# Early-fusion block on one core: the order of the state, decay and selection matmuls

**Profile.** The page is one execution under the profiler, slowest core; times in us unless marked ns, Lnnn a source line. Parts: engine busy times, 40 slices in busy tenths (PEclk is TensorE's granted clock), DMA queues, the critical chain, the costliest instruction groups (busy, mean ns, idle before and its releaser), DMA issues.

```text
span 353.6 us, 6180 instructions
## 1 busy us (share of the span) xinstructions
PE 344.6 (97%) x2244; PEld 244.2 (69%) x2244; DVE 274.1 (78%) x596; ACT 163.0 (46%) x296; POOL 24.1 (7%) x35
## 2 busy tenths in 40 slices
PE   6999899999999999999999999999999999999996
PEld 5874766678666876678666876678666876678665
DVE  3999799986999779986999779986999773445212
ACT  4566895207732485207732485207732465033110
POOL 4020200020000200020000200020000200000000
PEclk9999999999999999999999999999999999999999
DMA  7911013001300013001300012001100010001001
GB/s 209 321 26 75 0 26 104 2 1 49 105 16 1 0 62 104 0 0 48 105 14 0 0 62 104 0 0 48 29 0 0 2 39 3 0 0 40 2 0 39
DMA packets 11303, 14.45 MB, mean 41 GB/s; under 512 B 2132, under 2 KB 6936, under 8 KB 11288
## 3 DMA queue, kind: packets, MB, share of 16 engines
q1 hardware_dynamic: 11288, 14.25, 12.7%
HBM read 9.96 MB, written 2.73 MB: 36 GB/s over the span
## 4 chain that ended last, share of the span: by engine, by line
PE 88%; DVE 6%; DMA 2%; POOL 1%; issue 1%; ACT 1%; DVEq 0%; POOLq 0%; SPq 0%
PE psQ L967 25%; PE psQ L968 24%; PE psQ L1011 12%; PE psB L960 6%; PE psA L918 5%; PE psB L918 4%; PE psB L926 3%; PE psA L892 3%; DMA img<-in_x_dram 2%; PE psB L930 2%; PE psA L951 2%; PE psB L968 1%; PE psB L967 1%; DVE edge L579 1%; POOL gray L343 0%
## 5 line engine op out<-in xcount | busy, mean ns | idle before, releaser
L967 PE MATMUL psQ<-r0h,w 128*128 128x333 f16 x512 | 145.9, 304 | 0.0
L968 PE MATMUL psQ<-r0l,w 128*128 128x333 f16 x512 | 145.8, 304 | 0.0
L967 PEld LDWEIGHTS psQ<-r0h,w 128*128 128x128 f16 x512 | 49.5, 97 | 26.7 <-issue 3.7
L968 PEld LDWEIGHTS psQ<-r0l,w 128*128 128x128 f16 x512 | 49.5, 97 | 24.0 <-issue 1.3
L566 DVE SCALAR_TENSOR_TENSOR edge<-gray,taps,edge 128x512 f32<-128x512 f32 x96 | 65.6, 747 | 0.2
L724 DVE SCALAR_TENSOR_TENSOR r1l<-psQ,r1h 128x666 f16<-128x666 f32 x32 | 27.2, 851 | 33.0 <-ACT r1h L452 33.0
L452 ACT ACTIVATE r1h<-psQ 128x666 f16<-128x666 f32 x32 | 23.2, 724 | 61.9 <-PE psQ L968 61.9
L1011 PE MATMUL psQ<-w,r1h 128*128 128x256 f16 (+1 forms) x192 | 42.8, 273 | 0.0
L1011 PE MATMUL psQ<-w,r1l 128*128 128x256 f16 (+1 forms) x192 | 42.8, 272 | 0.0
L409 ACT ACTIVATE norm<-h,nmr,rs 128x256 f32<-128x256 f32 x21 | 11.1, 591 | 53.4 <-DVE nmr L708 53.4
L352 POOL TENSOR_TENSOR rs<-var,neg_half 128x3 f32<-128x3 f32 x16 | 13.6, 865 | 223.4 <-DVE var L624 223.4
(11 more groups left out here) (116 smaller groups left out, 485.6 us busy)
## 6 DMA issues: line engine op xcount, KB each, us to landing
img<-in_x_dram SPq DMA_DIRECT2D x7, 768.0 KB, 4.6
out_dram<-outb SPq DMA_DIRECT2D x8, 256.0 KB
gray<-gray SPq DMA_DIRECT2D x12, 112.0 KB, 2.1
k_raw<-in_L_ffn_k_dram SPq DMA_DIRECT2D x1, 1024.0 KB, 10.4
img<-in_x_dram SPq DMA_DIRECT2D x3, 256.0 KB, 4.7
w_in<-in_w_pack_dram SPq DMA_DIRECT2D x1, 704.0 KB, 8.1
h<-in_txt_dram SPq DMA_DIRECT2D x8, 77.0 KB
out_dram<-outb SPq DMA_DIRECT2D x8, 77.0 KB
```

The costliest lines, as they stand in the source:

```text
L967: mm(dst, lhs, high[:, k, 0:S], start=first, stop=False)
L968: return mm(dst, lhs, low[:, k, 0:S], start=False, stop=last)
```

**Starting point.**

| What | Value |
|---|---|
| time, median of 3 runs | 355.82 us (355.65 to 356.87) |
| span of the profiled execution | 353.6 us |
| TensorE matmul (PE) busy | 344.6 us, 97% |
| TensorE weight load (PEld) busy | 244.2 us, 69% |
| VectorE (DVE) busy | 274.1 us, 78% |
| ScalarE (ACT) busy | 163.0 us, 46% |
| granted TensorE clock, mean | 1.000 |
| share of TensorE in the chain that ended last | 88% |

**Task.**

```python
x_state = jnp.tanh(mixed @ Wsin + bsin)       # 64 wide
decay = jax.nn.sigmoid(mixed @ Wd + bd)       # 64 wide
select = jax.nn.sigmoid(mixed @ Wsel + bsel)  # 64 wide
...
state = dt * state + (1.0 - dt) * xt          # scan over the tokens
...
y = select * states @ Wso + bso
g = jax.nn.sigmoid(mixed @ Wg + bg)
out = (g * y + (1.0 - g) * u) @ Wout + bout   # u = tanh(mixed @ Wi + bi)
```

**Modification.** The two chunks of the state and decay projection are issued one behind the other, and the four selection matmuls behind them, where before each chunk's state matmul was followed by its selection matmuls. The matmuls, their operands and the order of the signals are the same.

```diff
                 for k in range(NF):
                     wait(pe, mix, n, k + 1)
-                    first, last = k == 0, k == NF - 1
-                    sd_mm = mm(Bk[:, 0, 0:S], w_sd[:, k], mixT[:, k], start=first, stop=last)
-                    if last:
-                        sd_mm.then_inc(pe_sd.sem, 1)
+                    sd_mm = mm(Bk[:, 0, 0:S], w_sd[:, k], mixT[:, k], start=(k == 0), stop=(k == NF - 1))
+                sd_mm.then_inc(pe_sd.sem, 1)
+                for k in range(NF):
                     for half, (lo, hi) in enumerate(SEL_TOKENS):
                         sel_mm = mm(Bk[half * SD:(half + 1) * SD, 1, 0:hi - lo], w_sel[:, k], mixT[:, k, lo:hi],
-                                    start=first, stop=last)
-                        if last:
+                                    start=(k == 0), stop=(k == NF - 1))
+                        if k == NF - 1:
                             sel_mm.then_inc(pe_sd.sem, 1)
```

**Forecast.** TensorE, busy throughout the loop, was taken as the bound. A saved exit (0.20 us) and up to 0.15 us of group start, taken as 0.30 us per image over seven images, gave 2.1 us: 353.7 us, range 353.0 to 355.2 us.

**After the run.**

| | before | after |
|---|---|---|
| time, median of 6 runs each | 356.35 us (355.65 to 357.03) | 352.26 us (351.20 to 354.12) |
| span of the profiled execution | 353.6 us | 349.9 us (its time: 351.67 us) |
| one loop step, from state block to state block | 39.78 us | 39.16 us |
| TensorE matmul busy | 344.6 us, 97% | 340.8 us, 97% |
| VectorE busy | 274.1 us, 78% | 273.4 us, 78% |

Runs with a mean granted clock of 0.995 instead of 1.0 took 1.4 to 1.7 us longer in every kernel here, which widens all spreads; spans and steps of profiles at clock 1.0 compare best.

What follows compares the result with a forecast made beforehand.

Steps and rivals of the forecast that it cites:

- the saving on TensorE itself: State block: two of four width changes between state and selection matmuls go, saving 0.20 to 0.35 us per image, 0.30 taken.
- Leaving a half-width group: TensorE, from selection matmuls back to full-width work: costs 0.20 us, and one such exit per image disappears.
- the second group, directly behind the first: Second selection group in the state block: stops paying its start, 0.28 us instead of 0.43 us, up to 0.15 us more.
- six pieces in the block: State block: an image's six state and selection pieces stand end to end on TensorE, 2.18 us, eight times in all.
- the first image saves next to nothing: First image's state block: saves nothing, as its second state matmul waits for VectorE's mixed tokens in either order.
- TensorE ran on without gaps: Loop: TensorE runs on without gaps, so all 2.1 us saved over seven images are on the path.
- its case for the other side: Unpaired selection matmuls eat the saved exit; with VectorE work ahead of the mixer output also waited for, about 356.2 us.
- hurts nobody: Loop: the state result comes about 0.6 us earlier, said to hurt nobody; no gain was counted for it.
- The feared loss: State block: eight selection matmuls in a row lose their pairing, eight passes of 0.14 us, 1.1 us against 0.86 us.

**Why the prediction was wrong.**

The forecast was 353.7 us, with a range of 353.0 to 355.2 us; the kernel took 352.26 us. The direction was right, the gain too small: 2.1 us were forecast, 4.1 us came (356.35 to 352.26 us). The state block below is the state, decay and selection matmuls of one image; `zT` is the tokens that VectorE blends for the mixer output.

**The main cause.** The saving on TensorE became a gain only because the state also came earlier. In the loop ScalarE now takes up decay and state 1.16 us after the start of the state block instead of 1.79 us, VectorE's 0.54 us of idle time per step goes, and with it TensorE's wait for `zT`, from the second loop step on. With TensorE's new order kept and only the state held back until the selection was done, the kernel took 357.04 us, against 356.04 us for the kernel before in the same comparison: the whole gain was gone. With the state held back in the same way, but VectorE's idle time filled by an edge tap (a multiply-add of an edge map, moved ahead of the scan), the kernel took 353.23 us, 0.84% less than the kernel before, and its loop step 39.26 us, against 39.16 us in the changed kernel and 39.91 us with the state held back alone.

**Right: the saving on TensorE itself.** Leaving a half-width group was priced at 0.20 us, and the second group, directly behind the first, at 0.28 us instead of 0.43 us; 0.20 to 0.35 us per image were forecast and 0.30 taken. The forecast's text counts six pieces in the block; it has four (0.56 + 0.43 + 0.76 + 0.43 = 2.18 us), and the sum uses these. The block shrank from 2.18 to 1.84 us, 0.34 us, and the eight selection records took 0.72 us, 0.29 us more than four (0.43 us). The Trainium skill, "TensorEngine Tiling (Array Packing)", section "Tiling Modes", says that a change of the tiling mode drains the engine. The trace agrees: the first full-width weight load behind a selection group began after 0.24 us of idle time, and the exit cost 0.20 us.

**Right: the first image saves next to nothing.** It was put at nothing. Its second state matmul waited for VectorE's mixed tokens after the change too, with 0.19 us of idle time just before it. From its first state matmul to the first state block of the loop it took 27.59 us after and 27.68 us before.

**Wrong: that TensorE ran on without gaps, so that its own saving was the whole sum.** The chain of waits gave the loop to TensorE without a break, but its pieces held waits: the mixer output took 2.81 us per loop step and 2.59 us in the last image, where VectorE has no edge work. The list of TensorE's waits in the kernel before has `zT` with up to 0.4 us in each step. The forecast spoke of a wait for VectorE's work only as a danger, in its case for the other side. Of a step's 0.62 us (39.78 to 39.16 us), the state block gives 0.34 us, the mixer output 0.22 us and the transposes 0.06 us. Six such steps and 0.34 us of the last mixer come to 4.06 us: 2.38 us of TensorE's own work, 0.3 us more than forecast, and 1.68 us of waits, which the forecast lacked. The two profiles differ by 3.7 us, since that of after was already 0.41 us later at the first state matmul of all.

**Wrong: that a state 0.6 us earlier "hurts nobody" and so counts for nothing.** The size was right (0.63 us), its worth was not asked. When the state alone came early and TensorE left the half-width groups as often as before, the kernel took 353.57 us, 0.66% less than before. When TensorE's order was the old one and one edge tap filled VectorE's idle time, it took 354.50 us, 0.62% less. The two savings don't simply add: with the state late and VectorE's idle time left as it was, TensorE's 0.34 us were worth nothing, for TensorE then only waited longer for `zT`.

**The feared loss didn't occur.** Issued in a row, the selection matmuls could have run one after another instead of in pairs. They kept their pairing: 0.72 us for the eight records, not 1.1 us.

**What to carry to other kernels.**

A reordering on the busiest engine moves two things, how long that engine needs and when each of its results lands, and both must be priced: follow the earlier result through the other engines until it meets the busy engine again. A chain of waits that is all one engine can hide stalls inside its pieces; compare a piece with another instance of the same work where the suspected supplier is idle, here 2.81 with 2.59 us. If VectorE idles for a result and is late further on, work moved into that idle time can be worth as much as an earlier result: here one edge tap moved, with TensorE untouched, gave 0.62%, and the earlier state alone 0.66%.

**What was not expected of the hardware.**

TensorE's busy share was 97% both before and after, though its work shrank and a wait vanished: the wait for `zT` appeared as idle time of the weight load (up to 0.39 us), as matmul records that started 0.38 us apart instead of 0.21 us (at 111.44 and 111.82 us) and as a longer record (441 instead of 379 ns at most), not as idle time of the matmuls. The Trainium skill, "Perfetto Trace Analysis", section "Identifying the Most-Contended Engine", warns that the matmul's busy share is no good measure of how close one is to the roofline, the best that the engine allows. The trace agrees: TensorE counted as busy for all of a step's 39.78 us before and for all of its 39.16 us after.
